# A global convolution on one core: one of the two t operations of a channel pair made by ScalarE instead of GpSimd

**Profiler page.** One profiled execution on the slowest core, in us unless ns is written; L12 is line 12 of the kernel. 1 busy time (PEld: TensorE's weight loads), 2 busy tenths in 40 slices (PEclk: granted clock), 3 DMA queues, 4 the chain that ended last, 5 costly groups with the idle time before them and its releaser, 6 DMA issues.

```text
span 795.8 us, 17371 instructions
## 1 busy us (share of the span) xinstructions
PE 721.8 (91%) x6784; PEld 624.6 (78%) x6784; DVE 589.8 (74%) x1039; ACT 540.8 (68%) x703; POOL 610.9 (77%) x756
## 2 busy tenths in 40 slices
PE   0477999899989999998999998989999999999997
PEld 0265788677877788887888787878888888888886
DVE  8778568875877698676697977667877777776444
ACT  6766766676667678976567789446766676666661
POOL 3079895887688979999688899887777777778770
PEclk9998999999989999999999999999999999999999
DMA  9354674767656867767577687568787777764443
GB/s 314 136 160 159 215 241 147 247 216 226 198 183 214 244 194 244 256 215 252 171 243 242 195 282 236 190 212 255 229 266 247 238 240 238 258 194 139 142 143 132
DMA packets 134736, 170.13 MB, mean 214 GB/s; under 512 B 2944, under 2 KB 68736, under 8 KB 134656
## 3 DMA queue, kind: packets, MB, share of 16 engines
q1 hardware_dynamic: 134656, 169.03, 66.3%
HBM read 101.39 MB, written 67.63 MB: 212 GB/s over the span
## 4 chain that ended last, share of the span: by engine, by line
PE 49%; POOL 25%; DVE 13%; issue 8%; ACT 3%; DMA 1%; SPq 0%; POOLq 0%; DVEq 0%; ACTq 0%
PE y_ps L705 25%; PE z_ps L687 22%; POOL xl L431 9%; POOL t_sb L435 8%; DVE t_sb L841 3%; DVE zl L827 2%; DVE bst L810 2%; POOL g_a L378 2%; POOL ang L378 2%; DVE osc L848 2%; ACT zh L584 1%; PE gen_ps L732 1%; POOL osc L378 1%; DVE v L878 1%; POOL nw L405 1%
## 5 line engine op out<-in xcount | busy, mean ns | idle before, releaser
L705 PE MATMUL y_ps<-W,zh 128*128 128x256 f16 x2048 | 355.9, 278 | 18.2 <-DVE t_sb L841 18.2
L687 PE MATMUL z_ps<-W,xh 128*128 128x256 f16 x2048 | 344.9, 273 | 4.5 <-DMA W<-v_rows 3.6
L431 POOL TENSOR_TENSOR xl<-u_sb,xh 128x1024 f16<-128x1024 f32 x128 | 273.4, 2136 | 47.1 <-ACT xh L576 47.1
L705 PE MATMUL y_ps<-W,zl 128*128 128x256 f16 x1024 | 282.5, 276 | 0.0
L827 DVE SCALAR_TENSOR_TENSOR zl<-z_ps,zh 128x512 f16<-128x512 f32 x256 | 164.5, 684 | 155.8 <-ACT zh L584 155.8
L687 PE MATMUL z_ps<-W,xl 128*128 128x256 f16 x1024 | 278.7, 272 | 0.0
L705 PEld LDWEIGHTS y_ps<-W,zh 128*128 128x128 f16 x2048 | 198.6, 98 | 53.3 <-DVE zl L827 20.6
L584 ACT ACTIVATE zh<-z_ps 128x1024 f16<-128x1024 f32 x128 | 130.0, 1016 | 159.5 <-PE z_ps L687 159.5
L687 PEld LDWEIGHTS z_ps<-W,xh 128*128 128x128 f16 x2048 | 199.1, 98 | 31.1 <-DMA W<-v_rows 4.5
L435 POOL TENSOR_SCALAR t_sb<-x_sb,t_coef 128x512 f32<-128x512 f32 x256 | 205.4, 812 | 0.0
L841 DVE SCALAR_TENSOR_TENSOR t_sb<-y_ps,y_bc,t_sb 128x512 f32<-128x512 f32 x256 | 181.1, 742 | 26.1 <-PE y_ps L705 26.1
(11 more groups left out here) (130 smaller groups left out, 347.7 us busy)
## 6 DMA issues: line engine op xcount, KB each, us to landing
x_sb<-in_x SPq DMA_DIRECT2D x64, 1024.0 KB, 5.5
out<-t_sb SPq DMA_DIRECT2D x63, 1024.0 KB, 5.5
W<-v_rows SPq DMA_DIRECT2D x31, 1032.0 KB, 8.6
out<-t_sb SPq DMA_DIRECT2D x2, 512.0 KB, 2.8
W<-v_rows SPq DMA_DIRECT2D x4, 129.0 KB, 3.1
W<-v_rows SPq DMA_DIRECT2D x1, 516.0 KB, 5.2
c_in<-in_coefs SPq DMA_DIRECT2D x1, 256.0 KB, 2.6
v_rows<-v SPq DMA_DIRECT2D x16, 16.0 KB
```

The costliest lines, as they stand in the source:

```text
L431: pool.tensor_tensor(xl[:, n % 4], u_sb[:, n % 4], xh[:, n % 4], ALU.subtract).then_inc(xl_done, 1)
L687: ins = pe.matmul(z_ps[:, n % 2, i, L * t:L * t + L], u[:, n % 4, 2 * i + s, t, :], W[:, g % 2, row + half, s:s + L], start=n_mm == 0, sto ...
L705: ins = pe.matmul(y_ps[:, i, L * s:L * s + L], z[:, n % 2, 2 * i + t, s, :], W[:, w, row + half, t:t + L], start=n_mm == 0, stop=n_mm == 5)
```

**Old kernel.**

- time, median of 3 runs: 795.6 us (793.53 to 795.87)
- profiled execution, its own time / span: 797.81 / 795.8 us
- TensorE busy: 721.8 us (91%)
- GpSimd busy: 610.9 us (77%)
- VectorE busy: 589.8 us (74%)
- ScalarE busy: 540.8 us (68%)
- mean granted TensorE clock: 0.983
- chain that ended last, by engine: TensorE 49%, GpSimd 25%, VectorE 13%, ScalarE 3%

**Task.**

```python
def _gn(v, G=32, eps=1e-5):            # per batch and group of 4 channels
    ...
    return ((g - m) / jnp.sqrt(s + eps)).reshape(v.shape)

k1 = _bidir_pad(_ssm_kernel(A_re0, A_im0, C_re0, C_im0, log_dt0, Lk1), L1)
k2 = _bidir_pad(_ssm_kernel(A_re1, A_im1, C_re1, C_im1, log_dt1, Lk2), L2)
...
y = jnp.fft.irfftn(y_f, s=(P1, P2), axes=(-2, -1))[..., :L1, :L2]
y = y + jnp.einsum('bhxy,ch->bchxy', u, D)
...
x = x + conv(_gn(x))
```

**Change tried.** For each pair n, t of the first channel (c = 0 or 2 of the unit) is made by ScalarE with an activation (Identity with scale and bias), right after xh; t of the second channel stays on GpSimd. A semaphore of its own counts ScalarE's part. The result step of VectorE and the reload of x wait for both.

```diff
@@ sync @@
                 if U + 8 < UNITS:
                     sp.wait_ge(u_done, 2 * U + 2)
                     sp.wait_ge(t_done, 2 * U + 2)
+                    sp.wait_ge(t_first_done, 2 * U + 2)
                     load_x(U + 8)
@@ gpsimd, split(n) @@
                 pool.tensor_tensor(xl[:, n % 4], u_sb[:, n % 4], xh[:, n % 4], ALU.subtract).then_inc(xl_done, 1)
                 if U >= 4:
                     pool.wait_ge(stored[U % 4], 16 * (U // 4))
-                for c in (2 * (n % 2), 2 * (n % 2) + 1):
-                    ins = pool.tensor_scalar(t_sb[:, U % 4, c, :], x_sb[:, U % 8, c, :],
-                                             t_coef[:, kk, 0, b, c:c + 1], t_coef[:, kk, 1, b, c:c + 1],
-                                             ALU.mult, ALU.add)
-                ins.then_inc(t_done, 1)
+                c = 2 * (n % 2) + 1
+                pool.tensor_scalar(t_sb[:, U % 4, c, :], x_sb[:, U % 8, c, :],
+                                   t_coef[:, kk, 0, b, c:c + 1], t_coef[:, kk, 1, b, c:c + 1],
+                                   ALU.mult, ALU.add).then_inc(t_done, 1)
@@ scalar, split(n) @@
                 act.activation(xh[:, n % 4], u_sb[:, n % 4], ACT.Copy).then_inc(xh_done, 1)
+                U, c = n // 2, 2 * (n % 2)
+                if n == 0:
+                    act.wait_ge(s_kturn, 1)
+                if U >= 4:
+                    act.wait_ge(stored[U % 4], 16 * (U // 4))
+                act.activation(t_sb[:, U % 4, c, :], x_sb[:, U % 8, c, :], ACT.Identity,
+                               bias=t_coef[:, kk, 1, b, c:c + 1], scale=t_coef[:, kk, 0, b, c:c + 1]
+                               ).then_inc(t_first_done, 1)
@@ vector, results(n) @@
+                dve.wait_ge(t_first_done, n + 1)
                 dve.wait_ge(t_done, n + 1)
```

More of the change, by code:

```diff
@@ L217, in conv_block @@
         t_done = sem("t_done")
+        t_first_done = sem("t_first_done")
         s1_done = sem("first_product_done")
```

**Effect.** Change in run time: -1.3%.

The changed kernel took 784.3 us (784.15 to 784.34, 4 runs). The kernel before, run beside it, took 795.2 us: a ratio of 0.9865, with a 95% interval of 0.9848 to 0.9882, faster by 11 us. The two profiled executions differ a little more, 795.8 against 782.3 us of span, 13.5 us.

A forecast was written before the change was run, and what follows sets the result against it. TensorE sets the pace (about 95% busy), so only its waits can shrink: 12 + 6 = 18 us back, less 5 us for late zh, leaves 13: 795.6 - 13 = 782.6, about 783 us, range 772 to 797 (8 in 10).

The forecast's parts named there:

- the sum: TensorE's waits: 12 + 6 = 18 us come back, 5 us given back for late zh, leaving 13 us off 795.6.
- what can come back is waiting: 12 us of table waits and 6 us of waits for the result step: TensorE's waits: two thirds of 17.6 us for GpSimd's table work and a third of 18.2 us for VectorE's result step return.
- ScalarE's operation takes 0.65 to 0.8 us, about 90 us in all: ScalarE's 128 new t operations of 512 elements, priced from u_sb's 1329 ns; ScalarE then stands at some 630 us, below TensorE.
- I give back 5 us for pairs in which ScalarE hands zh over late: ScalarE's queue: sines, exponentials and the new t in a row delay zh in some pairs, costing 5 us.
- t now stands ahead of zh and waits for the store: ScalarE's queue: late zh delays the second product; 0.1 us a pair, nothing given back, gives about 808 us.
- the other side: The whole kernel getting slower instead of faster; slower by over 0.3% was given a chance of 0.12.

**Why the prediction came true, and which of its terms were off.**

The prediction was 783 us with a range of 772 to 797; the kernel took 784.3 us. The direction and the reason were right: GpSimd's relief shortens waits of TensorE, and ScalarE's new work takes part of it back. But the relief is worth 23 us where the sum had 18, and ScalarE's work costs 10 to 12 us where it had 5. That the two errors cancel to 1.3 us is luck.

**Main cause.** GpSimd goes through its queue in order, and the change takes one t of 0.8 us out of each step from in front of the table work that VectorE and TensorE wait for. With the first t of each pair left out from pair 8 on and given to nobody, the kernel took 774.2 us against 797.4 for the kernel before beside it, 23 us less. ScalarE's operations then take 10 us back (784.3 against 774.2 us; 12 us by the ratios to the kernel before). With the extra operations on ScalarE but both t still on GpSimd, the kernel took 809.2 us, 12 us more than before. The total of GpSimd's work is not needed for the gain: with both t kept on GpSimd but behind its table steps the kernel took 774.4 us, with GpSimd as busy as ever (612.8 us). The two kernels near 774 us get there by different waits. The order helped where VectorE waits for the angles (the wait of TensorE for the result step fell from 18.2 to 6.8 us, in part because VectorE's constants no longer ran beside xl); it did nothing for the wait for the table product g_a (8.9 to 8.8 us), which fell only where a t was gone (to 1.8 us).

**Step "what can come back is waiting: 12 us of table waits and 6 us of waits for the result step".** The sizes were good for the relief alone: TensorE's waits for GpSimd's table work fell from 17.6 to 7.5 us (10.1) and that for the result step from 18.2 to 11.3 us (6.9). In the changed kernel 8.3 us of the first came back and 0.1 us of the second. What the sum left out was TensorE's own busy time. It fell by 4.4 us for the same matmuls, at a mean granted clock of 0.991 against 0.983. Before, one second product after a wait of 1.64 us took 4.40 us, where the same one after the change took 2.75 us at a granted clock of 1.00; but after an equal wait 78 us later in the kernel before, the product took 2.75 us as well. So fewer waits go with fewer stretches at the low clock, and how much of the 4.4 us the change itself gives is open. The low level is half the high one: right after its longest wait in the tables, 5.6 us, the kernel before needed 5.28 us for 24 matmuls that take 2.65 us at full clock, with a granted clock of 0.50. The Trainium skill ("TensorE: Matmul & The Clock Gate", What's actually happening) has the same two levels, 1.2 GHz when idle and 2.4 GHz when busy, and the trace agrees.

**Step "ScalarE's operation takes 0.65 to 0.8 us, about 90 us in all".** It took 799 ns, 102 us in all, the top of that estimate. It has half the elements of the operation it was priced from (1329 ns), but more than half of the time. The Trainium skill ("ScalarE: Activation LUTs", What ACT_TABLE_LOAD costs) gives 186 ns plus 0.833 ns per element, and about 93 ns for each per-partition operand; with scale and bias that is an estimate of 798 ns, which the trace meets.

**Step "I give back 5 us for pairs in which ScalarE hands zh over late".** The mechanism was right and the size was off: it is 10 to 12 us. ScalarE as a whole did have idle time (its wait before zh fell from 159.5 to 69.7 us), but not where the tables of 32 channels are made. There, in the two pairs read, its chain from one zh to the next took 5.87 and 4.87 us, 10.7 us for both, against 9.4 us with t left out, while TensorE needs 5.3 us for a pair where nothing holds it up, 10.6 us for both. At 0.65 to 0.7 us a pair, the 8.5 us by which the two kernels part between pairs 36 and 84 would be some twelve such pairs; that is an estimate, and they were not counted. A sum over the whole span hid this. The wait for the result step shows the same thing: relief took 6.9 us from it, and ScalarE's load brought it back to 18.1 us.

**Step "t now stands ahead of zh and waits for the store" as the way to the other side.** No wait of ScalarE for a store shows in its list of waits after the change. Nor is it mainly the place ahead of zh: with t moved behind zh, or to the end of the step, the kernel took 782.6 us both times, only 2 us less by the medians. Most of the cost is the length of ScalarE's queue in those pairs.

**What stays open.** How much VectorE's constants add that no longer run beside GpSimd's xl. Where both t were kept in those steps and one was left out elsewhere, the constants stayed slow (1418 ns) and the kernel took 777.6 us, so 19 us of the relief do not need it; 3 to 4 us may or may not. In the change those constants took 1187 ns a piece instead of 1563, 3.8 us of VectorE in all. What decides whether a wait is followed by the low clock is open. Whether the 2 us for moving ScalarE's t are real is not settled either, since the two profiled executions lie on either side of that of the changed kernel.

**What to carry to other kernels.**

Before moving work off an engine that runs late, look at what stands ahead of the awaited operation in its queue: here, putting the t that nobody needs for another three pairs behind the table work that VectorE and TensorE wait for was worth twice the move. Where the engine works without a pause up to the awaited operation, order gains nothing and only less work does. Whether an engine can take work is read from the stretch in which it is busiest, one step of the loop at a time, and not from its idle time over the span. A wait of TensorE can cost more than its length, since the matmuls after it may run at the low clock: 6 of 12 waits of 1.5 us or more were followed by it before, 3 of 10 after.

**What the runs showed of the hardware that was not expected.**

VectorE's tensor_scalar on float32 from SBUF to SBUF (128x512) took 2.35 us where it started beside GpSimd's xl (a tensor_tensor of 2.14 us with two inputs from SBUF), and 0.47 us beside GpSimd's t (a tensor_scalar), no more than with GpSimd idle (0.48 us). GpSimd's t in turn took 1.01 us at that place instead of 0.78. The Trainium skill ("GPSIMD Engine Reference", 1. Specifications) says that GpSimd shares its SBUF interfaces with VectorE, and names operations of VectorE in a 2-port mode or with two SBUF inputs as those that contend. The trace agrees as far as it goes: batch statistics with one input kept their 677 to 678 ns in the kernel before and after. Which mode the slowed tensor_scalar ran in, no run shows.

In one place a wait of 1.64 us of TensorE was followed by 24 matmuls that took 1.65 us longer than at full clock, so that this wait cost twice; an equal wait at the same place of the next part of the tables was followed by none of it.
